# Layer-1 preparation in three stages a round, the shared expert ahead of the stacks, and the rank from sums

## The chip, the cores and the metric

The kernel runs on one core of a Trainium2 chip. The metric is the time of one execution on the device in microseconds (us), the median of several. The core has five engines with instruction queues of their own: TensorE (PE, with its weight loads as PEld), VectorE (DVE), ScalarE (ACT), GpSimd (POOL) and SyncE (SP, which here only issues transfers). The queues meet through semaphores that are written by hand.

## The reference

Two layers act on `x` of 2048 tokens by 128; each adds attention times a gate to the stream. The gate of a layer is the SiLU of a mixture of experts.

```python
xn = _layernorm(x)
s = _L0_attn_ref(xn, ...)          # 16 heads, causal, then a windowed one
g = _silu(_L0_ffn_ref(xn, ...))    # 8 experts, 2 a token, one shared
x = x + s * g
xn = _layernorm(x)
s = _L1_attn_ref(xn, ...)          # 8 heads of 16, softmax over all tokens
g = _silu(_L1_ffn_ref(xn, ...))    # gate weights over 8 experts, top 2, shared expert
x = x + s * g
```

In layer 1, `q`, `k` and `v` are products of `xn` with a folded weight of 128x384 plus a bias, the router gives nine columns of logits (eight experts and the gate of the shared expert), an expert is `silu(g) * u` of width 176 and a projection down, and the shared expert is two such halves of 176 for all tokens.

## The kernel before

The 2048 tokens are 16 tiles of 128, in `NG` = 4 groups of 512. Everything around the change is ordered by hand: each engine's program is written out, and the semaphore counts tie them.

**Preparation of layer 1** (`act_prep1`, `pe_prep1`, `dve_prep1`) runs in five rounds. Round r does the front half of group r (the new `x`, its layer norm on VectorE, transposes and the projections on TensorE, the copy of the transposed group by ScalarE) and, mixed into it, the back half of group r-1: `q` and `k` are split into three bf16 parts each (`h` by ScalarE at L1496, a difference on VectorE at L1560, `m` by ScalarE at L1498, a difference at L1566), 24 transposes bring them to PSUM (L1532), and ScalarE copies them out to `pT` (L1515).

**The stacks.** For each group SP writes `pT` to DRAM (`parts_dram`, L1602), waits until it has landed, and reads it back in twelve transfers (L1607) that lay the products' parts under each other in `stack`. A layer-1 score is then one bf16 product of 98 rows. ScalarE may overwrite `pT` only when the group before has been written out: `wait_past(act, S.scr, 32 * b)`.

**Shared expert.** Eight steps k (two halves by four groups) of `up1` (three matmuls of 512 columns), `silu1` on ScalarE, `mult1` on VectorE, `down1` of the step before (sixteen matmuls), and `moe_add` on VectorE, which needs the shared expert's gate. Beside each step TensorE computes some of the "early maxima": 128 products of 512 columns from the stacks (L1249) whose maximum VectorE reduces (L1266); `SHARED_MAX` says how many stand before each step. What the shared expert leaves of the 128 is spread over the 42 steps of the block stage.

**Routing.** `route_logits`, `route_probs`, `route_top`, `route_gates` (VectorE) choose two experts for each token; `pe_rank` counts on TensorE, for each token and expert, how many tokens before it chose the expert; `dve_slots` (parts 0 to 5) turns that into slots and signals `slot`. GpSimd then scatters the rows of `xn` into expert order in 32 indirect transfers (L1965). When they have landed, SP fetches blocks of 128 rows (L1439), and the **block stage** (`b1_pe`, `b1_act`, `b1_dve`) computes 39 blocks. Layer 1's attention follows. Layer 0 has the same routing, in the middle of its attention; its `pe_rank` is issued between two score products.

TensorE may not start the shared expert before its wait for all stacks:

```python
pe.wait_ge(s_stk1, 2 * len(PRODUCTS1) * 16 * NG)
for k in range(2 * NG):
    if k == 1:
        pe_rank(pe, R1, MC, 3)
```

## Time and profile before

| | |
|---|---|
| median of 3 runs | 1307.16 us (1303.27 to 1307.4) |
| profiled execution, its time | 1304.16 us |
| its span, first to last instruction | 1302.4 us |
| TensorE busy | 1037.4 us (80%) |
| ScalarE busy | 811.6 us (62%) |
| VectorE busy | 697.6 us (54%) |
| GpSimd busy | 166.0 us (13%) |
| mean granted TensorE clock | 0.899 |

A busy share is a mean over stages with different limits, so that the table says only that no engine is full. What limits a stage is read from who waits for whom in it. Times inside the execution count from the start of the span. Preparation of layer 1 runs from about 650 to 718 us, the shared expert from 753 to 822, the block stage from 829 to 923, and layer 1's attention from there to the end.

### The profile page before, as it was taken

To read this page: it belongs to the slowest core of one execution; us is meant where nothing else is said; L and a number is where in the kernel's file an instruction comes from. 1 tells how busy PE (TensorE), PEld (TensorE's weight loads), DVE (VectorE), ACT (ScalarE), POOL (GpSimd) and SP (SyncE) were. 2 spreads that over 40 slices of the span, in tenths; PEclk is the share of its full clock that TensorE was granted. 3 is DMA by queue.
4 is the path that set the end of the run, shared out by engine and by line. 5 is a ranking of instruction groups with operands and counts; after the bars stand their busy time and mean duration, and the time that the engine had idled before them with its cause. 6 is when DMAs were issued, how large, how long until landed. Compare 5 with 4: busy or idle time off the path is not lost.

```text
span 1302.4 us, 21331 instructions
## 1 busy us (share of the span) xinstructions
PE 1037.4 (80%) x7662; PEld 513.8 (39%) x7662; DVE 697.6 (54%) x1435; ACT 811.6 (62%) x1115; POOL 166.0 (13%) x147
## 2 busy tenths in 40 slices
PE   4767888888887777698644088688899998999998
PEld 3643242221217677665433055577322222222211
DVE  5555533121112333367756238698788887888601
ACT  5567969999994555465535111244566666666797
POOL 1000005400000000053520006200481000000000
PEclk9888989999999887857857578899899999999999
DMA  6000001200005544410009902366210000000000
GB/s 182 1 1 1 2 1 35 70 1 1 1 1 178 161 142 134 137 56 17 18 9 136 138 10 64 124 200 190 59 37 1 1 1 1 1 1 1 2 17 17
DMA packets 69552, 69.94 MB, mean 54 GB/s; under 512 B 8880, under 2 KB 55888, under 8 KB 69456
## 3 DMA queue, kind: packets, MB, share of 16 engines
q1 hardware_dynamic: 65296, 60.25, 18.0%
q0 software_dynamic: 4096, 8.40, 2.1%
q8 instruction: 60, 0.98, 0.3%
q14 instruction: 36, 0.29, 0.1%
q10 hardware_dynamic: 64, 0.01, 0.0%
HBM read 52.50 MB, written 16.06 MB: 53 GB/s over the span
## 4 chain that ended last, share of the span: by engine, by line
PE 50%; ACT 18%; DVE 13%; issue 10%; DMA 5%; POOL 2%; SPq 2%; ACTq 0%; DVEq 0%; POOLq 0%
ACT sb_ring L1999 9%; PE ps L1324 8%; PE ps L1249 7%; PE ps L1307 7%; PE ps L684 5%; DMA sb_xs<-xs_dram 2%; POOL xs_dram L1965 2%; DVE sb_mxp L1258 2%; PE ps L1070 2%; DVE sb_mxp L1266 2%; PE ps L795 2%; PE ps L1079 2%; DVE sb_ring L671 1%; DMA parts_dram<-sb_pT 1%; PE ps L940 1%
## 5 line engine op out<-in xcount | busy, mean ns | idle before, releaser
L1316 ACT ACTIVATE sb_ring<-ps 128x1024 f32<-128x1024 f32 x256 | 249.1, 1021 | 106.3 <-PE ps L1307 105.4
L1999 ACT ACTIVATE sb_ring<-ps 128x1024 f32<-128x1024 f32 (+1 forms) x288 | 255.4, 1029 | 26.2 <-PE ps L684 15.9
L1258 DVE TENSOR_REDUCE sb_mxp<-ps 128x512 f32 (+1 forms) x384 | 241.3, 684 | 55.6 <-PE ps L1249 55.6
L1249 PE MATMUL ps<-sb_stack 96*128 96x512 bf16 x512 | 186.2, 392 | 18.7 <-DVE sb_mxp L1266 10.9
L684 PE MATMUL ps<-sb_ring,sb_v_all 128*32 128x512 f32 (+3 forms) x1280 | 149.5, 548 | 17.7 <-DVE sb_ring L671 16.7
L1307 PE MATMUL ps<-sb_stack 98*128 98x512 bf16 x512 | 152.3, 384 | 11.1 <-DVE sb_mxp L1258 6.0
L1324 PE MATMUL ps<-sb_ring,sb_v_all 128*32 128x512 f32 x1024 | 138.1, 611 | 0.0
L658 PE MATMUL ps<-sb_stack 32*128 32x512 f16 (+3 forms) x640 | 93.3, 360 | 23.7 <-ACT sb_ring L1999 13.5
L1266 DVE TENSOR_REDUCE sb_mxp<-ps 128x1 f32<-128x512 f32 x128 | 82.5, 686 | 49.9 <-PE ps L1249 48.0
L1249 PEld LDWEIGHTS ps<-sb_stack 96*128 96x128 bf16 x512 | 45.6, 99 | 161.0 <-DVE sb_mxp L1258 107.5
L715 DVE COPY sb_oT<-ps 128x512 f32<-128x512 f32 x16 | 11.1, 691 | 151.0 <-PE ps L684 151.0
L658 PEld LDWEIGHTS ps<-sb_stack 32*128 32x128 f16 x640 | 24.6, 92 | 147.6 <-ACT sb_ring L1999 140.0
L1957 POOL DMA_INDIRECT sb_xnT_all<-ys_dram,sb_idx x32 | 36.8, 1149 | 346.4 <-DMA ys_dram<-sb_ys 308.7
L1307 PEld LDWEIGHTS ps<-sb_stack 98*128 98x128 bf16 x512 | 45.4, 99 | 84.9 <-ACT sb_ring L1316 39.7
L671 DVE TENSOR_TENSOR sb_ring<-sb_ring,sb_tri 128x256 f32<-128x256 f32 (+1 forms) x96 | 48.0, 513 | 53.7 <-ACT sb_ring L1999 52.5
L782 ACT ACTIVATE sb_ring<-ps 128x640 f32<-128x640 f32 (+1 forms) x64 | 44.0, 697 | 27.4 <-PE ps L770 27.3
L1948 POOL DMA_INDIRECT xs_dram<-sb_s_all,sb_idx x32 | 31.7, 990 | 209.8 <-DVEq L1037 200.3
L1193 PE MATMUL ps<-sb_xnT_all,sb_wup 128*128 128x512 f32 (+1 forms) x48 | 30.1, 714 | 34.1 <-DMA sb_stack<-parts_dram 33.3
L788 DVE TENSOR_TENSOR sb_ring<-sb_ring,sb_band 128x640 f32<-128x640 f32 (+1 forms) x64 | 50.3, 811 | 10.1 <-ACT sb_ring L782 9.1
L1203 ACT ACTIVATE sb_ring<-ps 128x512 f32<-128x512 f32 x8 | 4.8, 597 | 75.0 <-PE ps L1193 75.0
L1103 DVE COPY sb_ys<-ps 128x128 f32<-128x128 f32 x39 | 11.3, 290 | 73.9 <-PE ps L1079 73.9
L684 PEld LDWEIGHTS ps<-sb_ring,sb_v_all 128*32 128x32 f32 x1280 | 27.6, 109 | 59.0 <-issue 29.8
(246 smaller groups left out, 1495.8 us busy)
## 6 DMA issues: line engine op xcount, KB each, us to landing
sb_stack<-parts_dram SPq DMA_DIRECT2D x48, 128.0 KB, 6.6
sb_wup<-in_up SPq DMA_DIRECT2D x21, 256.0 KB, 2.6
sb_wdn<-in_dn SPq DMA_DIRECT2D x21, 256.0 KB, 3.0
sb_ring<-in_up SPq DMA_DIRECT2D x19, 256.0 KB, 2.6
sb_ring<-in_dn SPq DMA_DIRECT2D x19, 256.0 KB, 3.1
parts_dram<-sb_pT SPq DMA_DIRECT2D x8, 384.0 KB, 6.0
...
```

The costliest lines, as they stand in the source:

```text
L658: last = PE_.matmul(ps[:, 2 * (h % 3) + j % 2, at:at + w], k0s[0][KS0 * j:KS0 * (j + 1), kv, bass.ts(kb, P)], q0s[0][KS0 * j:KS0 * (j + 1) ...
L671: V.tensor_tensor(p, p, tri[:, :].unsqueeze(1).unsqueeze(1).broadcast_to([P, 2, s, P]), ALU.mult)\
L684: last = PE_.matmul(ps[32 * h:32 * h + 32, bank, q0:GT], v_all[:, kb, kv, :], ring[:, 2 * par + h // 2, x:x + w], start=first, stop=last_s ...
L782: S_.activation(ring[:, m, 0:4 * w].rearrange("p (b q) -> p b q", b=2), ps[:, b:b + 2, 0:2 * w], ACT.Exp, scale=EXP0).then_inc(AL.prob, 1)
L788: V.tensor_tensor(p, p, band[:, 0:w].unsqueeze(1).broadcast_to([P, 4, w]), ALU.mult).then_inc(al_msk, 1)
L1249: PE_.matmul(ps[:, bank, :], q1s[0:KS1, ds(hd + h0, 1), q0 + P * t:q0 + P * (t + 1)].rearrange("p o q -> p (o q)"), k1s[0:KS1, ds(hd + h0, ...
L1258: V.tensor_reduce(mxp[:, u % 2, ds(4 * hd + t, 1), kc:kc + 1], ps[:, max_bank(t, kc, spare)[0], :].unsqueeze(1), AX.X, ALU.max).then_inc(M ...
L1266: V.tensor_reduce(mxp[:, p // 64, p % 64 // 4:p % 64 // 4 + 1, p % 4:p % 4 + 1], ps[:, 6 + p % 2, :].unsqueeze(1), AX.X, ALU.max).then_inc ...
L1307: last = PE_.matmul(ps[:, h, :], k1s[0:KM1, h0 + h, ds(P * kb, P)], q1s[0:KM1, h0 + h, q0:q0 + GT], start=True, stop=True)
L1316: S_.activation(ring[:, 2 * par + w, :], ps[:, 2 * w:2 * w + 2, :].rearrange("p b n -> p (b n)"), ACT.Exp, scale=float(HD1) ** -0.5).then_ ...
L1324: last = PE_.matmul(ps[32 * h:32 * h + 32, bank, :], v_all[:, n % NKB, h0 + h, :], ring[:, 2 * par + w, (h % 2) * GT:(h % 2 + 1) * GT], st ...
L1999: S_.activation(ring[:, 2 * par + u, 0:2 * w].rearrange("p (h q) -> p h q", h=2), ps[:, 2 * ((2 * n + u) % 3):2 * ((2 * n + u) % 3) + 2, 0 ...
```

## The change

1. Preparation runs in six rounds of three stages. Round r does the norm of group r, the transposes, projections and router of group r-1, and the splitting of group r-2.
2. The wait for all stacks moves from before step 0 of the shared expert to before step 5. `SHARED_MAX` gives no early maxima to steps 0 to 4 and 8, 8 and 14 to steps 5, 6 and 7 (30 in place of 33).
3. `route_probs` and `route_top` follow `mult1` of step 0 and `route_gates` that of step 1, where all came ahead of step 0; `pe_rank` moves from ahead of step 1 to behind `up1` of step 2; `dve_slots` parts 0 to 4 stand in step 2 and part 5 in step 3.
4. In both layers the rank comes from sums that VectorE makes first: six new operations in `route_gates`, and `pe_rank` has four matmuls where it had 33.

```diff
+        def tiles_before(x, back):
+
+            lo = 768 + 192 * x + E0 * (8 - back)
+            return rr[:, lo:lo + P].rearrange("p (t e) -> p t e", t=NT)
...
+            link(V.memset(rr[:, 2 * 384:3 * 384], 0.0))
+            link(V.tensor_copy(tiles_before(0, 0), sel[:, :, :]))
+            for i in range(4):
+                link(V.tensor_tensor(tiles_before((i + 1) % 2, 0), tiles_before(i % 2, 0), tiles_before(i % 2, 1 << i),
+                                     ALU.add))
...
-        R0_STEPS, R1_STEPS = 8 + 2 * NT, 11 + 2 * NT
+        R0_STEPS, R1_STEPS = 14 + 2 * NT, 17 + 2 * NT
...
-            for s in range(1, NT):
-                PE_.matmul(ps[:, bank, s * E0:P], ones[:, :], flat[:, 0:P - s * E0], start=False, stop=(s == NT - 1),
-                           skip_group_check=True)
-            for t in range(NT):
-                PE_.matmul(ps[:, bank, P:P + E0], ones[:, :], sel[:, t, :], start=(t == 0), stop=(t == NT - 1),
-                           skip_group_check=True)
+            up_to = rr[:, 768 + 7 * E0:768 + 24 * E0]
+            PE_.matmul(ps[:, bank, 0:P], ones[:, :], up_to[:, 0:P], start=False, stop=True, skip_group_check=True)
+            PE_.matmul(ps[:, bank, P:P + E0], ones[:, :], up_to[:, P:P + E0], start=True, stop=True,
...
-        SHARED_MAX = (0, 2, 4, 6, 9, 15, 21, 27, 33)
+        SHARED_MAX = (0, 0, 0, 0, 0, 0, 8, 16, 30)
...
-        def act_prep1(act, f, b):
+        def act_prep1(act, a, m, b):
+            if m is not None:
+                act_xnT(act, NG + m, m)
             if b is not None:
                 act.wait_ge(S.qkvc, 2 * (2 * NG + b) + 2)
                 wait_past(act, S.pT, b)
                 S_.activation(parts1[:, :, 0, :], qkv_st[:, :, 0:2 * P], ACT.Copy).then_inc(S.h, 1)
+            if a is not None:
+                act.wait_ge(S.cen, NG + a + 1)
+                S_.activation(sq_ln, cen, ACT.Square).then_inc(S.sq, 1)
+            if b is not None:
                 act.wait_ge(S.r1, b + 1)
                 S_.activation(parts1[:, :, 1, :], res1, ACT.Copy).then_inc(S.m, 1)
-            if f is not None:
-                n = NG + f
-                act.wait_ge(S.cen, n + 1)
-                S_.activation(sq_ln, cen, ACT.Square).then_inc(S.sq, 1)
-                act.wait_ge(S.var, n + 1)
+            if a is not None:
+                act.wait_ge(S.var, NG + a + 1)
                 act_root(STAT4, S.std)
             if b is not None:
                 S_.activation(v_all[:, ds(TPG * b, TPG), :, 0:HD1],
                               qkv_st[:, :, 2 * P:3 * P].rearrange("p t (h d) -> p t h d", d=HD1),
                               ACT.Copy).then_inc(S.vc, 1)
-            if f is not None:
-                act_xnT(act, n, f)
+            if m is not None:
+                act.wait_ge(S.lg, NG + m + 1)
+                S_.activation(lg[:, ds(TPG * m, TPG), :],
+                              ps[:, 0, 0:TPG * (E0 + 1)].rearrange("p (t e) -> p t e", t=TPG),
+                              ACT.Copy).then_inc(S.lgc, 1)
...
+        def dve_prep1(dve, a, m, b):
+            link = Chain(dve, S.dch, NG * (KF0[0] + KF0[1] + 2 * KB0) + (0 if a is None else a) * KF1)
+            if a is not None:
+                dve.wait_ge(S.xn, NG + a)
+                link(V.tensor_tensor(cen, grp(s_all, a), grp(acc, a), ALU.mult))
+                link(V.tensor_tensor(cen, grp(x_all, a), cen, ALU.add))
+                dve_centre(dve, link, cen, keep=grp(x_all, a))
             if b is not None:
                 dve.wait_ge(S.h, b + 1)
                 V.tensor_tensor(res1, qkv_st[:, :, 0:2 * P], parts1[:, :, 0, :], ALU.subtract).then_inc(S.r1, 1)
-            if f is not None:
-                dve_centre(dve, link, cen, keep=grp(x_all, f))
+            if a is not None:
+                dve.wait_ge(S.sq, NG + a + 1)
+                mean_square(link, sq_ln, STAT4, 1.0 / P, LN_EPS, S.var)
             if b is not None:
                 dve.wait_ge(S.m, b + 1)
                 dve.wait_ge(S.r1, b + 1)
                 V.tensor_tensor(parts1[:, :, 2, :], res1, parts1[:, :, 1, :], ALU.subtract).then_inc(S.l, 1)
-            if f is not None:
-                dve.wait_ge(S.sq, n + 1)
-                mean_square(link, sq_ln, STAT4, 1.0 / P, LN_EPS, S.var)
-                dve_xn(dve, link, n, grp(s_all, f))
-                wait_past(dve, S.h, f)
+            if a is not None:
+                dve.wait_ge(S.std, NG + a + 1)
+                link(V.reciprocal(st4[:, 0, :], st4[:, 2, :]))
+                V.tensor_tensor(grp(s_all, a), cen, over(st4[:, 0, :], P), ALU.mult).then_inc(S.xn, 1)
+                assert link.k == KF1
+            if m is not None:
+                n = NG + m
+                wait_past(dve, S.h, m)
                 dve.wait_ge(S.vc, n + NG)
                 for t in range(TPG):
                     if t % 2 == 0:
-                        dve.wait_ge(S.qkv, 2 * NG + 2 * f + 1 + t // 2)
+                        dve.wait_ge(S.qkv, 2 * NG + 2 * m + 1 + t // 2)
                     last = V.tensor_tensor(qkv_st[:, t, :], ps[:, B1[t], 0:3 * P], bias1[:, :], ALU.add)
                 last.then_inc(S.qkvc, 2)
-                dve.wait_ge(S.qkvc, 2 * (n + NG) + 2)
-                assert link.k == KF1
+
+        def rounds1():
+
+            inside = lambda x: x if 0 <= x < NG else None
+            return [(inside(r), inside(r - 1), inside(r - 2)) for r in range(NG + 2)]
...
-            pe.wait_ge(s_stk1, 2 * len(PRODUCTS1) * 16 * NG)
             for k in range(2 * NG):
                 e, g = k // NG, k % NG
-                if k == 1:
-                    pe_rank(pe, R1, MC, 3)
+                if k == 5:
+                    pe.wait_ge(s_stk1, 2 * len(PRODUCTS1) * 16 * NG)
...
+                if k == 2:
+                    pe_rank(pe, R1, MC, 3)
...
-            route_probs(dve, R1)
-            route_top(dve, R1)
-            route_gates(dve, R1, True)
...
+                if k == 0:
+                    route_probs(dve, R1)
+                    route_top(dve, R1)
+                if k == 1:
+                    route_gates(dve, R1, True)
+                for part in {2: (0, 1, 2, 3, 4), 3: (5,)}.get(k, ()):
```

**VectorE, a full round of preparation** (here `sb_ring` holds the centred group, `sb_s_all` the normed one, `sb_qkv_st` the projections). Before:

```order
L1557 TENSOR_TENSOR sb_ring<-sb_x_all,sb_ring 128x512
L1560 TENSOR_TENSOR sb_rr<-sb_qkv_st,sb_parts 128x1024
L400 TENSOR_REDUCE sb_st<-sb_ring 128x4
L402 COPY sb_x_all<-sb_ring 128x512
L404 TENSOR_SCALAR sb_st<-sb_st 128x4
L405 TENSOR_TENSOR sb_ring<-sb_ring,sb_st 128x512
L1566 TENSOR_TENSOR sb_parts<-sb_rr,sb_parts 128x4x256
L392 TENSOR_REDUCE sb_st<-sb_ring 128x4
L393 TENSOR_SCALAR sb_st<-sb_st 128x4
L410 RECIPROCAL sb_st<-sb_st 128x4
L412 TENSOR_TENSOR sb_s_all<-sb_ring,sb_st 128x512
L1576 TENSOR_TENSOR sb_qkv_st<-ps,sb_bias 128x384 x4
```

Of the change (the round with the norm of group 3, the projections of group 2, the splitting of group 1):

```order
L1566 TENSOR_TENSOR sb_ring<-sb_x_all,sb_ring 128x512
L400 TENSOR_REDUCE sb_st<-sb_ring 128x4
L402 COPY sb_x_all<-sb_ring 128x512
L404 TENSOR_SCALAR sb_st<-sb_st 128x4
L405 TENSOR_TENSOR sb_ring<-sb_ring,sb_st 128x512
L1570 TENSOR_TENSOR sb_rr<-sb_qkv_st,sb_parts 128x1024
L392 TENSOR_REDUCE sb_st<-sb_ring 128x4
L393 TENSOR_SCALAR sb_st<-sb_st 128x4
L1577 TENSOR_TENSOR sb_parts<-sb_rr,sb_parts 128x4x256
L1580 RECIPROCAL sb_st<-sb_st 128x4
L1581 TENSOR_TENSOR sb_s_all<-sb_ring,sb_st 128x512
L1590 TENSOR_TENSOR sb_qkv_st<-ps,sb_bias 128x384 x4
```

The rows are nearly the same ones. What has moved is the group that each belongs to: L1581 writes the normed group that the next round projects, and L1590 reads projections of the group normed a round earlier, where L1576 read those of the group normed just above it.

**ScalarE, the same place.** Before:

```order
L1496 ACTIVATE sb_parts<-sb_qkv_st 128x4x256
L1498 ACTIVATE sb_parts<-sb_rr 128x4x256
L1502 ACTIVATE sb_ring<-sb_ring 128x512
L396 ACTIVATE sb_st<-sb_st 128x4
L1506 ACTIVATE sb_v_all<-sb_qkv_st 128x32x16
L562 ACTIVATE sb_aT_st<-ps 128x512
L564 ACTIVATE sb_xnT_all<-sb_aT_st 128x512
L1515 ACTIVATE sb_pT<-ps 128x1536 x2
L1520 ACTIVATE sb_lg<-ps 128x36
```

Of the change:

```order
L562 ACTIVATE sb_aT_st<-ps 128x512
L564 ACTIVATE sb_xnT_all<-sb_aT_st 128x512
L1506 ACTIVATE sb_parts<-sb_qkv_st 128x4x256
L1509 ACTIVATE sb_ring<-sb_ring 128x512
L1512 ACTIVATE sb_parts<-sb_rr 128x4x256
L396 ACTIVATE sb_st<-sb_st 128x4
L1517 ACTIVATE sb_v_all<-sb_qkv_st 128x32x16
L1522 ACTIVATE sb_lg<-ps 128x36
L1529 ACTIVATE sb_pT<-ps 128x1536 x2
```

The two copies of the transposed group (L562, L564) have moved from behind the norm's square root to the round's head, and the copy-out of the parts (L1529, before L1515) has stayed at its end.

**TensorE, the shared expert's first steps** (L1193, then L1201, is `up1`; L893, then L903, `down1`; L1249 an early maximum; L979 to L986, then L989 to L994, the rank). Before:

```order
L1193 MATMUL ps<-sb_xnT_all,sb_wup 128x512
L1249 MATMUL ps<-sb_stack 128x512
L1193 MATMUL ps<-sb_xnT_all,sb_wup 128x512
L1249 MATMUL ps<-sb_stack 128x512
L1193 MATMUL ps<-sb_xnT_all,sb_wup 112x512
L979 MATMUL ps<-sb_sel,sb_tri 128x128
L981 MATMUL ps<-sb_sel,sb_ones 128x120
L981 MATMUL ps<-sb_sel,sb_ones 128x112
...
L984 MATMUL ps<-sb_sel,sb_ones 128x8 x16
L986 MATMUL ps<-sb_tri,sb_ones 128x128
L1193 MATMUL ps<-sb_xnT_all,sb_wup 128x512
```

Of the change:

```order
L1201 MATMUL ps<-sb_xnT_all,sb_wup 128x512 x2
L1201 MATMUL ps<-sb_xnT_all,sb_wup 112x512
L1201 MATMUL ps<-sb_xnT_all,sb_wup 128x512 x2
L1201 MATMUL ps<-sb_xnT_all,sb_wup 112x512
L903 MATMUL ps<-sb_wdn,sb_ring 128x128 x8
L1201 MATMUL ps<-sb_xnT_all,sb_wup 128x512 x2
L1201 MATMUL ps<-sb_xnT_all,sb_wup 112x512
L989 MATMUL ps<-sb_sel,sb_tri 128x128
L991 MATMUL ps<-sb_rr,sb_ones 128x128
L992 MATMUL ps<-sb_rr,sb_ones 128x8
L994 MATMUL ps<-sb_tri,sb_ones 128x128
L903 MATMUL ps<-sb_wdn,sb_ring 128x128 x8
```

The maxima between the first products are gone, the rank stands one step later and has four matmuls.

## Rows read from the trace of the kernel before

**Rows 1.** Waits from 645 to 760 us: total, times, longest.

```profile
PE ps L1193 <- DMA sb_stack<-parts_dram: 33.3, 1, 33.3
```

**Rows 2.** Timeline of SP's queue from 676 us: start, us, line, operation.

```profile
685.71 6.58 SPq L1607 DMA_DIRECT2D sb_stack<-parts_dram  x12
...
720.76 6.31 SPq L1607 DMA_DIRECT2D sb_stack<-parts_dram  x12
...
738.04 6.30 SPq L1607 DMA_DIRECT2D sb_stack<-parts_dram  x12
```

**Rows 3.** Timeline of ScalarE from 676 us; in brackets idle before, releaser.

```profile
679.30 2.77 ACT L1515 ACTIVATE sb_pT<-ps 128x1536 bf16<-128x1536 bf16 x2
...
720.67 2.79 ACT L1515 ACTIVATE sb_pT<-ps 128x1536 bf16<-128x1536 bf16 x2 [4.30 <-DMA parts_dram<-sb_pT]
```

**Rows 4.** Timeline of one preparation round, all engines.

```profile
701.41 1.06 ACT L1498 ACTIVATE sb_parts<-sb_rr 128x1024 bf16<-128x1024 f32 x1 [1.65 <-DVE sb_rr L1560]
...
703.16 1.22 DVE L1566 TENSOR_TENSOR sb_parts<-sb_rr,sb_parts 128x1024 bf16<-128x1024 f32 x1
...
704.43 2.74 PE L1532 MATMUL ps<-sb_identb,sb_parts 128*128 128x128 bf16 x24 [6.03 <-DVE sb_parts L1566]
...
707.78 0.60 ACT L562 ACTIVATE sb_aT_st<-ps 128x512 f32<-128x512 f32 x1 [1.85 <-PE ps L417]
```

**Rows 5.** Chain that ended last, 640 to 960 us: start, us, what.

```profile
753.17 2.04 PE ps L1193 x2
755.64 1.71 PE ps L1193 x2
...
785.50 1.01 POOL xs_dram L1965
```

**Rows 6.** The same chain in the block stage.

```profile
829.19 0.45 PE ps L1372
...
836.61 1.88 DVE sb_mxp L1266 x3
...
865.38 2.81 DMA sb_xs<-xs_dram
```

**Rows 7.** Timeline, VectorE's routing and TensorE's projection down.

```profile
725.24 0.29 DVE L853 TENSOR_REDUCE sb_rs<-sb_lg 128x16 f32<-128x128 f32 x1 [5.52 <-ACT sb_lg L884]
...
731.00 0.18 DVE L877 COPY sb_gates<-sb_gates 128x16 f32<-128x16 f32 x1
...
774.18 0.29 DVE L1006 COPY sb_rr<-ps 128x128 f32<-128x128 f32 x1
...
784.49 0.18 DVE L1036 CAST sb_eblk<-sb_rr 128x39 int32<-128x39 f32 x1
...
787.07 3.62 PE L893 MATMUL ps<-sb_wdn,sb_ring 128*128 128x128 f32 x16
```

**Rows 8.** Timeline, the products of `mult1` in two steps that follow each other.

```profile
795.61 1.40 DVE L1213 TENSOR_TENSOR sb_ring<-sb_ring,ps 128x512 f32<-128x512 f32 x2
...
802.50 1.40 DVE L1213 TENSOR_TENSOR sb_ring<-sb_ring,ps 128x512 f32<-128x512 f32 x2
```

**Rows 9.** Busy us of PE, PEld, DVE, ACT, POOL; granted clock, DMA share.

```profile
753.00:759.00 6.00, 5.83 (x9) 2.43 (x10) 1.88 (x3) 0.60 (x1) 0.00 (x0) 0.54 0.01 1
```

**Rows 10.** Timeline of layer 0's attention around its rank.

```profile
147.98 0.69 DVE L715 COPY sb_oT<-ps 128x512 f32<-128x512 f32 x1 [4.66 <-PE ps L684]
...
161.28 0.69 DVE L715 COPY sb_oT<-ps 128x512 f32<-128x512 f32 x1 [1.90 <-PE ps L684]
...
172.61 0.49 PE L979 MATMUL ps<-sb_sel,sb_tri 128*128 128x128 f32 x2
...
176.21 5.12 PE L984 MATMUL ps<-sb_sel,sb_ones 128*128 128x8 f32 x32
...
182.53 1.02 ACT L1999 ACTIVATE sb_ring<-ps 128x1024 f32<-128x1024 f32 x1 [8.54 <-PE ps L658]
...
184.43 0.69 DVE L715 COPY sb_oT<-ps 128x512 f32<-128x512 f32 x1 [14.51 <-PE ps L684]
```

More of the change, by code:

```diff
@@ L1667, in act_tail @@
             S_.activation(acc[:, :, :], acc[:, :, :], ACT.Silu).then_inc(s_silu, 1)
[L1668 to L1669 removed]
+            for a, m, b in rounds1():
+                act_prep1(act, a, m, b)
             route_act(act, R1, True)
@@ L1733, in pe_tail @@
             pe.wait_ge(AL.oT, NT)
-            for r in range(NG + 1):
-                pe_prep1(pe, *round_of(r))
+            for a, m, b in rounds1():
+                pe_prep1(pe, m, b)
             pe.wait_ge(S.pTc, 2 * NG)
```

47 lines of the change are left out of this document (17 added, 30 removed).

## Prediction

> **What bounds the kernel now.** I read first the waits between the end of layer 0 and the shared expert. One stands out: TensorE waits 33.3 us at L1193 for `sb_stack<-parts_dram` [rows 1], the first matmul of the shared expert waiting for the last transfer of the stacks. Then SP's queue, to see whether the stacks could come sooner. The twelve transfers of groups 0, 2 and 3 are issued at 685.71, 720.76 and 738.04 [rows 2]: two groups take 35.05 us (17.53 each), the next 17.28, and the last lands at 753.17, 15.1 us after its first issue. The pitch is the same while the engines prepare groups and while they stand idle, and equals those 15.1 us plus some 2.4 for the write of the next group that queues behind. So from 685.7 on the transfers, not the rounds, set the stacks' end. ScalarE shows it too: the copy-out of group 3 waited 4.30 us for the write of group 2 and began at 720.67 [rows 3], 41.4 us after that of group 0 at 679.30.
>
> Then the chain that ended last. From the shared expert's start at 753.17 it leads over rank and slots to the first scatter at 785.50 [rows 5], and to the first transpose of the block stage at 829.19 [rows 6]. The 43.7 us between are 32 indirect transfers and the fetch behind them, and TensorE has run out of shared expert before they end. So layer 1's end hangs on when the **slots** are ready, and these hang on a shared expert that waits for stacks which the rank has no use for.
>
> Last, layer 0's attention around its own rank. It is paced by ScalarE; a set ends with L715 at 147.98, 161.28 and 184.43 [rows 10]: 13.30 us without the rank, 23.15 with it. 9.85 us are the rank's, and ScalarE stood idle for 8.54 of them.
>
> **The change, part by part.**
>
> *Three stages a round.* The same operations run in both orders. What counts is the first copy-out, since the transfers go by pitch from there. In the new order group 0 is split in the third round. The additions that end the second one stand behind the norm of group 1 and end at about 669.9, 1.1 us later than before (the timeline has them end at 668.75). Then come the norm of group 2 up to its centring (3.4), the first difference (1.22), m (1.06), the second difference (1.22) and 24 transposes (2.74) [rows 4], with 0.2 for handing over: 679.7, against 679.30. Full rounds become shorter, since the copies of L562 and L564, h, m, both differences, the transposes and the copy-out make a ring of 11.6 us, but that gives nothing: group 1 must be out only before 700, and the copy-outs of groups 2 and 3 are gated by the writes ahead of them at +24 and +41.4. So the last copy-out ends at 679.7 + 41.4 + 2.8 = 723.8, and the stacks land at 753.5, as before. Value 0; bounds: -1.5, and +6.4 if a transposed group still comes in ScalarE's way between m and the copy-out, as from 701.41 to 707.78 [rows 4].
>
> *No wait for the stacks.* TensorE starts at 723.8 in place of 753.17. It has stood idle, so it starts at the lower clock: 0.54 of full in the first six us of before [rows 9], a pair of records at 1.71 us [rows 5], sixteen matmuls down at 3.62 [rows 7]. At that clock `up1` takes 4.7 and a step with `down1` 8.3; without maxima beside it TensorE reaches the end of `up1` of step 2 at 723.8 + 4.7 + 8.3 + 4.7 = 741.5, and the rank of four matmuls ends at 743.3 (eight records; the first two take 0.49 in layer 0 [rows 10], I take 1.8 at the low clock). VectorE gets there at the same time: `mult1` of step 0 ends at 729.9, then come probabilities, top and gates (725.24 to 731.18, 5.9 [rows 7]), the six new operations (0.29 for 128x128 [rows 7], a wider memset; 2.0 in all), two `mult1` of 1.40 [rows 8] and an addition of 1.1, which is 741.7, and with the wait for the third `silu1` 742.9. Slots: parts 0 to 4 stood between 774.18 and 784.67 [rows 7], 10.5 us, of which 3.6 are an addition, two maxima and a product that stand elsewhere now; 6.9 us from 743.3 is 750.2. The scatter began 0.8 behind, so 751.0 here, and the block stage 43.7 later at **794.7**, in place of 829.19: **34.5 us** gained. If the clock were high at once, VectorE's sum would rule and the scatter begin at 749.5; with hitches on both engines I allow 753. What waits behind the rank on TensorE is only `down1` of step 1.
>
> *Can the shared expert end before the scatter?* Steps 3 and 4 follow at 5.8 us each once the clock is up; VectorE ends step 4 at 758.5. Step 5 finds the stacks landed at 753.5 (three us before it asks). A step with six maxima took 802.50 - 795.61 = 6.89 us [rows 8], VectorE's pace; a maximum costs it 1.88 / 3 = 0.63 [rows 6]. So eight take 8.15, fourteen 11.9: 758.5 + 8.15 + 8.15 + 11.9 = 786.7, and 788.4 with the last addition. That is 6.3 us of cover; beyond it each us is lost.
>
> *Three more maxima in the block stage.* 98 in place of 95, 0.63 each, 1.9 us where VectorE sets the pace. For about half of the stage the chain runs over fetched rows instead (865.38, 2.81 us [rows 6]). I take **-0.9**, bounds 0 and -1.9.
>
> *Layer 0's rank.* From 172.61 to the score behind it, TensorE spent 9.27 us on 66 records, 5.12 of them on the 32 that sum over single tiles [rows 10]. Eight are left: 0.33 for the first pair, as much for the second, 0.3 and 0.7 for the others, 1.7 in all. ScalarE has 0.7 of that covered by what it still holds (9.27 less 8.54), so that about 1.0 of the 9.85 stays, and 0.1 for VectorE, which had 1.90 idle ahead of 161.28 [rows 10] and gets 2.0 more to do. The lower clock behind the rank may stay: the gain lies between 7.6 and 8.9, and I take **8.4**. Eight columns cost here as much as 128, 0.16 us a record: the weight load is paid, not the columns. The Trainium skill (TensorE: Matmul & The Clock Gate, "LDWEIGHTS") says that a load's time follows the number of weight columns, and gives a figure by which one of 128 takes about 107 ns; 58 records fewer would then be 6.2 us, an estimate from that page, against 7.6 by the rows, and the rows decide.
>
> **The sum.** 34.5 - 0.9 + 8.4 = 42.0 us. The profiled execution took 1304.16, 1.8 us more than its span, which stays. 1304.16 - 42.0 = 1262.2. The runs of before lie at 1303.27, 1307.16 and 1307.4; the mean of these and the profiled one is 1305.5, from which 42.0 gives **1263.5**.
>
> **Rivals.**
>
> *The shared expert ends last* (10%). The cover of 6.3 us is an estimate over five steps; four of them with a hitch of 2 to 3 us take it away, and with 5 us more the block stage starts at 799.7: 1268.5. For it speaks that VectorE has routing, slots and additions in steps 1 to 3; against it, that the maxima can't be slower than the rows.
>
> *Group 0 comes late* (6%). If both rounds ahead of the first copy-out keep the 6.4 us between m and L562 [rows 4], everything behind it moves by 12.8: 1276.3. Against it: L562 now stands at a round's head and waits for a group that was normed a round earlier.
>
> *Layer 0's gain is hidden* (3%), behind something else on ScalarE: 1263.5 + 8.4 = 1272. The 8.54 idle us of ScalarE speak against it.
>
> *The transfers slow down beside the shared expert: slower than before* (2%). From 723.8 to 753.5 all engines now work where they stood idle, and the first scatters may meet the last stacks. Step 5 then waits. Behind the landing come 28.2 us of steps and 1.7 of the last addition; with the 8.4 of layer 0 the kernel is slower only if the stacks land after 829.2 + 8.4 - 0.9 - 29.9 = 806.8, that is 53 us late, the pitch of the last two groups more than doubled. The pitch of 17.53 beside busy engines and 17.28 beside idle ones [rows 2] speaks against it. With a landing at 812 the time would be 1310.7. The Trainium skill (DMA: Bandwidth & Descriptors, "SWDGE vs HWDGE vs iDMA") says that a transfer engine takes turns between the queues that GpSimd and SP feed; by that rule the scatter would slow the stacks from 751.0 on, but at that time only 2.5 us of them are left.
>
> That the change doesn't do what it says is no case of weight: the waits are moved in plain sight. The likeliest case has 76%, and 3% are for what I don't see.
>
> **Chances and range.** The range takes in the scatter's bounds (749.5 to 753), the copy-out's bounds in part (-1.5 and +3), 0 to -1.9 for the maxima, 7.6 to 8.9 for layer 0, the spread of the runs (2 us either way) and the second case: 1256 to 1271. Faster by over 0.3% (3.9 us, about what a measurement of this kernel tells from no change) 97%, within it 1%, slower 2%.
>
> **What would show it.** In the changed profile: the first copy-out at 679.7 less the 8.4 of layer 0 (671.3), a pitch of 17.4 in SP's queue, the last copy-out waiting for its write, TensorE's first L1201 at 715.4, no wait for stacks ahead of step 5, the scatter at 742.6, the block stage at 786.3. In layer 0 a set of 14.3 us where 23.15 was, ScalarE idle about 1 us there. I am wrong if the block stage's first transpose waits for the last addition and not for fetched rows, if SP's pitch grows beside the shared expert, or if the first copy-out comes more than 3 us late.

## The result and the profile after

| | before | after |
|---|---|---|
| median | 1306.93 us (4 runs, 1303.27 to 1307.4) | 1255.93 us (4 runs, 1251.54 to 1260.91) |
| ratio after / before | | 0.9617, 95% interval 0.9574 to 0.9659 |
| profiled execution, its span | 1304.16, 1302.4 us | 1257.89, 1255.4 us |
| TensorE, ScalarE, VectorE busy | 1037.4, 811.6, 697.6 us | 1018.5, 810.8, 699.5 us |
| mean granted clock | 0.899 | 0.915 |

The kernel is faster by 51.0 us (3.8%) in the medians and by 46.3 us in the profiled pair. A second measurement of the changed kernel, on the chip on which its parts were measured (below), gave 0.9652 (0.9634 to 0.967), which is 45.5 us on 1306.9. The forecast was a gain of 42.0 us, from 1305.5 to 1263.5, with a range of 1256 to 1271. The first median lies at the lower edge of that range (0.07 us below 1256), the second, 1261.4 by its ratio, well inside.

Of the waits from 630 to 745 us (total, times, longest), the 33.3 us for the stacks [rows 1] are gone. TensorE now waits for the last copy-out, and the rank for the gates:

```profile
PE ps L1201 <- ACT sb_pT L1529: 10.7, 1, 10.7
PE ps L989 <- DVEq L888: 4.1, 1, 4.1
```

The timeline of SP's queue, the reads of groups 0 to 3, answers to [rows 2]:

```profile
672.26 6.58 SPq L1624 DMA_DIRECT2D sb_stack<-parts_dram  x12
689.41 6.31 SPq L1624 DMA_DIRECT2D sb_stack<-parts_dram  x12
707.39 6.31 SPq L1624 DMA_DIRECT2D sb_stack<-parts_dram  x12
724.89 6.30 SPq L1624 DMA_DIRECT2D sb_stack<-parts_dram  x12
```

The pitch is 17.15, 17.98 and 17.50 us, where it was 17.55, 17.50 and 17.28. TensorE works from 710 us on, and the fourth set landed at 740.90, 16.0 us after its first issue. With TensorE idle it took 15.0 in the kernel before and 14.9 to 15.7 in three runs below; with TensorE at work, 15.1 to 15.8 in eight. If a busy TensorE slows the transfers, it is by less than 1 us a set. ScalarE's copy-outs of groups 0, 1 and 3 answer to [rows 3]:

```profile
665.84 2.79 ACT L1529 ACTIVATE sb_pT<-ps 128x1536 bf16<-128x1536 bf16 x2 [3.29 <-PE ps L1557]
675.94 2.79 ACT L1529 ACTIVATE sb_pT<-ps 128x1536 bf16<-128x1536 bf16 x2 [1.20 <-PE ps L1557]
...
707.30 2.79 ACT L1529 ACTIVATE sb_pT<-ps 128x1536 bf16<-128x1536 bf16 x2 [11.38 <-DMA parts_dram<-sb_pT]
```

Groups 0 and 1 are 10.1 us apart, the last one waits 11.38 us for a write and stands 41.5 us behind the first. Then TensorE's timeline in the shared expert, which answers to [rows 5, 7]:

```profile
710.15 7.57 PE L1201 MATMUL ps<-sb_xnT_all,sb_wup 128*128 128x512 f32 x12 [10.69 <-ACT sb_pT L1529]
717.55 1.95 PE L903 MATMUL ps<-sb_wdn,sb_ring 128*128 128x128 f32 x16
...
726.16 0.80 PE L989 MATMUL ps<-sb_sel,sb_tri 128*128 128x128 f32 x2 [4.08 <-DVEq L888]
...
728.03 3.62 PE L903 MATMUL ps<-sb_wdn,sb_ring 128*128 128x128 f32 x16
```

It starts 43 us earlier than at 753.17. Sixteen matmuls of L903 take 1.95 us at the full clock (2.4 GHz) and 3.62 at half (1.2 GHz). The windows (busy us of PE, PEld, DVE, ACT, POOL; granted clock, DMA share, GB/s) show where the clock rose and fell:

```profile
714.00:716.00 2.00, 2.00 (x5) 0.76 (x5) 0.89 (x2) 1.15 (x2) 0.00 (x0) 0.87 1.14 114
724.00:726.00 2.00, 0.00 (x0) 0.00 (x0) 1.76 (x8) 0.00 (x0) 0.00 (x0) 0.69 0.06 6
```

It rose some 4.5 us behind TensorE's start, and it fell again while TensorE stood idle before the rank.

VectorE's products and maxima in steps 5 to 7, and the last addition, answer to [rows 8]:

```profile
745.43 1.40 DVE L1221 TENSOR_TENSOR sb_ring<-sb_ring,ps 128x512 f32<-128x512 f32 x2
...
753.07 1.40 DVE L1221 TENSOR_TENSOR sb_ring<-sb_ring,ps 128x512 f32<-128x512 f32 x2
...
762.14 7.11 DVE L1274 TENSOR_REDUCE sb_mxp<-ps 128x1 f32<-128x512 f32 x11
...
771.97 1.13 DVE L920 SCALAR_TENSOR_TENSOR sb_acc<-ps,sb_gates,sb_acc 128x128 f32<-128x128 f32 x4 [1.56 <-PE ps L903]
```

The chain that ended last runs over the scatter and the fetch, as in [rows 5, 6]:

```profile
736.32 1.01 POOL xs_dram L1983
...
775.53 2.23 DMA xs_dram<-sb_s_all,sb_idx
777.78 2.22 DMA sb_xs<-xs_dram
```

and TensorE's first transpose of the block stage waited for these rows, 8.21 us. The row at 741.08 is the first product of step 5, the step that must have the stacks: they had landed 0.2 us before it, and it waited for nothing.

```profile
741.08 1.02 PE L1201 MATMUL ps<-sb_xnT_all,sb_wup 128*128 128x512 f32 x2
...
780.14 0.45 PE L1380 MATMUL ps<-sb_ident,sb_xs 128*128 128x128 f32 x1 [8.21 <-DMA sb_xs<-xs_dram]
```

Layer 0's attention around its rank, VectorE's copies, answers to [rows 10]:

```profile
148.30 0.69 DVE L715 COPY sb_oT<-ps 128x512 f32<-128x512 f32 x1 [4.66 <-PE ps L684]
162.02 0.69 DVE L715 COPY sb_oT<-ps 128x512 f32<-128x512 f32 x1 [0.23 <-DVE sb_rr L881]
175.90 0.69 DVE L715 COPY sb_oT<-ps 128x512 f32<-128x512 f32 x1 [5.24 <-PE ps L684]
```

The set with the rank takes 13.88 us instead of 23.15; the one before it 13.72 instead of 13.30, since the copy now waits for the new sums.

**Where the 47.0 us of span went.** Both traces cut at the same instructions:

| stretch | before | after | gain |
|---|---|---|---|
| first instruction to the copy at 148 us | 147.98 | 148.30 | -0.3 |
| from there to the end of layer 0's attention | 243.94 | 235.09 | 8.85 |
| on to layer 0's last SiLU (unchanged code) | 255.72 | 251.00 | 4.7 |
| first square of layer 1's preparation to TensorE's start | 94.75 | 64.98 | 29.8 |
| TensorE's start to the first scatter | 32.33 | 26.17 | 6.2 |
| scatter to ScalarE's first copy in the block stage | 44.17 | 44.30 | -0.1 |
| from there to the first exponential of layer 1's attention | 95.20 | 97.30 | -2.1 |
| layer 1's attention | 377.5 | 377.5 | 0 |

### The profile page after: what moved, and what is told of

The parts are those of the page before. It is cut to its first block, busy times and chain, and to the rows that moved or that the text cites. A ratio compares the mean times of both kernels' runs of the same rounds, so it can differ in the third digit from the quotient of the medians.

```text
span 1255.4 us, 21104 instructions
## 1 busy us (share of the span) xinstructions
PE 1018.5 (81%) x7546; PEld 495.1 (39%) x7546; DVE 699.5 (56%) x1447; ACT 810.8 (65%) x1115; POOL 166.2 (13%) x147
## 4 chain that ended last, share of the span: by engine, by line
PE 48%; ACT 19%; DVE 16%; issue 9%; DMA 5%; POOL 2%; SPq 1%; ACTq 0%; DVEq 0%; POOLq 0%
ACT sb_ring L2017 9%; PE ps L1332 9%; PE ps L1257 8%; PE ps L1315 8%; PE ps L684 5%; POOL xs_dram L1983 2%; PE ps L1078 2%; DVE sb_mxp L1266 2%; DVE sb_mxp L1274 2%; PE ps L795 2%; DMA sb_xs<-xs_dram 2%; DMA parts_dram<-sb_pT 2%; PE ps L1087 2%; DVE sb_ring L671 2%; PE ps L950 1%
## 5 line engine op out<-in xcount | busy, mean ns | idle before, releaser
L684 PE MATMUL ps<-sb_ring,sb_v_all 128*32 128x512 f32 (+3 forms) x1280 | 148.6, 546 | 18.2 <-DVE sb_ring L671 17.2
L1966 POOL DMA_INDIRECT xs_dram<-sb_s_all,sb_idx x32 | 31.7, 990 | 201.2 <-DVEq L1045 191.8
L684 PEld LDWEIGHTS ps<-sb_ring,sb_v_all 128*32 128x32 f32 x1280 | 27.5, 109 | 59.0 <-issue 29.4
L795 PE MATMUL ps<-sb_ring,sb_v_all 128*32 128x128 f32 x512 | 34.9, 358 | 12.2 <-DVE sb_ring L788 12.0
L1983 POOL DMA_INDIRECT xs_dram<-sb_s_all,sb_idx x32 | 30.7, 960 | 100.9 <-DVEq L1045 91.5
```

The costliest lines, as they stand in the source:

```text
L684: last = PE_.matmul(ps[32 * h:32 * h + 32, bank, q0:GT], v_all[:, kb, kv, :], ring[:, 2 * par + h // 2, x:x + w], start=first, stop=last_s ...
L795: last = PE_.matmul(ps[32 * ct:32 * ct + 32, 4 + par, m * P:(m + 1) * P], v_all[:, t, HKV + kv, :], ring[:, m, at:at + P], start=(tile0 an ...
L1983: G_.indirect_dma_start(xs_dram, bass.IndirectOffsetOnAxis(ap=idx[:, k, t:t + 1], axis=0), s_all[:, t, :], None).then_inc(MC.scat, 16)
```

## Experiments

Theory: the change gains in layer 0's attention (the rank) and ahead of the scatter (the stack wait, and the rank again), and the rounds are worth nothing. Rivals: the rounds have a value of their own; the rank's records are hidden in layer 1; the 4.7 us in unchanged code come with the rank. All kernels were timed in five rounds beside the kernel before, and are compared by ratio; us are of 1306.9. "L0 attention" and "rest of L0" are the lengths of layer 0's two stretches, as in the table above. The last four columns are landmarks of each profile, counted from layer 1's first square: TensorE's start of the shared expert, the first scatter, ScalarE's first copy in the block stage, and the first exponential of layer 1's attention.

| kernel | ratio (95%) | L0 attention | rest of L0 | TensorE starts | scatter | block stage | attention |
|---|---|---|---|---|---|---|---|
| before | 1 | 243.9 | 255.7 | 94.8 | 127.1 | 171.3 | 266.5 |
| rank only | 0.9851 (0.9826 to 0.9876) | 235.1 | 250.9 | 94.2 | 117.0 | 161.2 | 256.7 |
| rounds only | 1.0012 (1.0000 to 1.0025) | 244.2 | 255.3 | 95.3 | 127.3 | 171.6 | 264.3 |
| shared expert only | 0.9816 (0.9798 to 0.9834) | 243.9 | 255.8 | 64.4 | 99.9 | 144.1 | 239.9 |
| whole change, first trace | 0.9617 (0.9574 to 0.9659) | 235.1 | 251.0 | 65.0 | 91.2 | 135.5 | 232.8 |
| whole change, again | 0.9652 (0.9634 to 0.9670) | 235.1 | 254.2 | 65.7 | 91.6 | 136.0 | 231.7 |
| stack wait put back | 0.9868 (0.9840 to 0.9895) | 235.1 | 257.2 | 94.5 | 121.1 | 165.5 | 259.7 |
| old rank in layer 0 | 0.9747 (0.9722 to 0.9773) | 244.7 | 255.2 | 64.9 | 91.1 | 135.3 | 230.8 |
| wide products in layer 0 | 0.9714 (0.9691 to 0.9737) | 242.8 | 250.0 | 64.6 | 91.0 | 135.4 | 233.2 |
| 43 maxima early | 0.9679 (0.9651 to 0.9707) | 235.1 | 254.2 | 64.6 | 91.1 | 136.8 | 230.4 |
| early routing | 0.9579 (0.9554 to 0.9605) | 235.1 | 250.6 | 64.3 | 72.2 | 127.3 | 222.3 |
| early routing, 20 maxima | 0.9564 (0.9538 to 0.9590) | 235.1 | 254.1 | 64.0 | 71.8 | 122.4 | 219.9 |
| early routing, wait at step 6 | 0.9513 (0.9485 to 0.9542) | 235.1 | 254.1 | 64.2 | 72.1 | 116.6 | 214.2 |

**The rank alone.** The kernel before with `tiles_before`, the six operations and the four matmuls:

```diff
-            for s in range(1, NT):
-                PE_.matmul(ps[:, bank, s * E0:P], ones[:, :], flat[:, 0:P - s * E0], ...
+            PE_.matmul(ps[:, bank, 0:P], ones[:, :], up_to[:, 0:P], start=False, stop=True, ...
```

> The kernel before with the rank from sums alone, in both layers. My terms: in layer 0's attention a set of 23.15 us becomes 13.9 (8.5 us gained); in layer 1 TensorE's 66 records between 758.90 and 767.11 (8.2 us at the lower clock) become 8 (about 2.2, as the changed kernel showed at that clock), and everything behind them, slots and scatter included, comes 6 us sooner. Sum 14.5: 1292.4 us against 1306.9. Open is a third piece: the changed kernel gained 4.7 us more between layer 0's attention and layer 1's preparation, where no instruction differs, at other granted clocks. Theory A (the earlier arrival shifts that stretch against TensorE's clock, so it comes with the rank): 19 us gained, 1288. Theory B (it is chance from run to run): 14.5 gained, and the granted clocks from 392 to 530 us as in the kernel before.

Measured: 19.5 us gained. In the profile the two parts of layer 0 gave 8.8 and 4.8, and layer 1 gave 10.1 ahead of the scatter, not 6; that execution was the fastest of six, so that its stretches add up to more than the median shows. TensorE's timeline from the rank on:

```profile
744.62 0.39 PE L989 MATMUL ps<-sb_sel,sb_tri 128*128 128x128 f32 x2
744.84 0.39 PE L991 MATMUL ps<-sb_rr,sb_ones 128*128 128x128 f32 x2
745.07 0.29 PE L992 MATMUL ps<-sb_rr,sb_ones 128*128 128x8 f32 x2
745.21 0.47 PE L994 MATMUL ps<-sb_tri,sb_ones 128*128 128x128 f32 x2
```

The rank stands 6 us behind TensorE's start, the clock has just risen (granted 0.87 from 744 to 746 us), and the next product follows 0.9 us later, where it followed 8.2 us later in the kernel before. Behind it the clock stays up (granted 1.00 from 746 us on), where it had fallen to half from 765 to 772. The working had taken the rank's time in both kernels as one at half clock; 7.3 us of the 10.1 are the rank itself, the other 3 mostly the clock behind it.

**The rounds alone.** Only the three preparation functions and `rounds1`:

```diff
-            for r in range(NG + 1):
-                dve_prep1(dve, *round_of(r))
+            for a, m, b in rounds1():
+                dve_prep1(dve, a, m, b)
```

> The kernel before with the three-stage rounds alone. My term was 0: the first copy-out of parts within 0.5 us of 679.30 and the stacks at the transfers' pitch from there, so the stacks land at 753 and the time stays at 1306.9, within 1 us. Rival: the rounds are worth something by themselves, since the changed kernel's rounds took 10 to 11 us and its first copy-out came only 0.2 later than in the old order: then the time falls by at least 2 us. In layer 0 nothing differs, so theory A of the rank's run expects no gain between 392 and 645 us here; theory B may show some.

Measured: 1.6 us slower (0 to 3.3), within the 0.3% that a measurement can't tell; the rival falls. Nor do the rounds help where the wait is gone: with the old ones TensorE starts the shared expert at 64.4 (next run), with the new ones at 64.0 to 65.7. ScalarE's copy-outs of groups 0, 1 and 3 show where the shorter rounds went:

```profile
677.99 2.79 ACT L1521 ACTIVATE sb_pT<-ps 128x1536 bf16<-128x1536 bf16 x2 [3.26 <-PE ps L1549]
688.09 2.79 ACT L1521 ACTIVATE sb_pT<-ps 128x1536 bf16<-128x1536 bf16 x2 [1.20 <-PE ps L1549]
...
720.22 2.79 ACT L1521 ACTIVATE sb_pT<-ps 128x1536 bf16<-128x1536 bf16 x2 [10.44 <-DMA parts_dram<-sb_pT]
```

Group 1 is out 10.1 us behind group 0 (15.98 in the old order), and then ScalarE waits 10.44 us for a write where it had waited 4.30 [rows 3]. The first copy-out stands 20.6 us behind the first square (20.9 before), the last one 42.2 behind the first (41.4). What the rounds save is spent in front of the transfers.

**The shared expert alone.** The stack wait, `SHARED_MAX` and the order of the routing, with old rounds and rank:

```diff
-            pe.wait_ge(s_stk1, 2 * len(PRODUCTS1) * 16 * NG)
             for k in range(2 * NG):
+                if k == 5:
+                    pe.wait_ge(s_stk1, 2 * len(PRODUCTS1) * 16 * NG)
```

> The kernel before with the shared expert ahead of the stacks alone (routing, slots and early maxima moved as in the change), old rounds and old rank. From the changed kernel's trace layer 1 gained 35.8 us up to the block stage. The old rank costs it 5.5 us more on TensorE at the lower clock behind the gates, and VectorE is spared six operations (2 us): 3.5 us less gain, 32.3; the block stage gives back 2.1. Sum 30.2: 1276.7 us. Rival: the rank's 66 records are hidden there, since VectorE has additions and products to do meanwhile: then 34 gained, 1273. The stack's transfers stay at a pitch of 17.4 us beside a busy TensorE, and step 5 does not wait for them.

Measured: 24.0 us gained, less than both numbers. TensorE starts 30.3 us sooner, as in the whole change, but the scatter is only 27.2 us sooner, against 35.9. The old rank on TensorE's timeline says why:

```profile
738.60 0.49 PE L979 MATMUL ps<-sb_sel,sb_tri 128*128 128x128 f32 x2 [1.99 <-DVEq L878]
738.93 5.77 PE L981 MATMUL ps<-sb_sel,sb_ones 128*128 128x120 f32 x30
744.55 6.97 PE L984 MATMUL ps<-sb_sel,sb_ones 128*128 128x8 f32 x32
751.38 0.77 PE L986 MATMUL ps<-sb_tri,sb_ones 128*128 128x128 f32 x2
```

13.3 us from 738.60 to 751.94, from the rank's first record to the next product, almost all at half clock (granted 0.50 from 740 to 756 us), and VectorE's slots waited 11.11 us for it. The rank's records were not hidden; they cost more in the new place than in the old one, where two thirds of them had run at the full clock (758.90 to 767.11, 8.2 us).

**The whole once more.**

> The changed kernel once more, on the chip of its three parts. The parts should add up: 14.5 + 0 + 30.2 = 44.7 us, and 2 more because the six sums and the four matmuls are on one path only in the whole; with theory A's 4.7 the parts add up to 49 to 51, which is what was measured (1306.9 - 1255.9 = 51.0). If they add up to less than the whole by over 3 us, a term is missing that needs two parts together.

Measured: 45.5 us. The parts add up to 19.5 - 1.6 + 24.0 = 41.9, so 3.6 are not in them. In the landmarks the block stage comes 10.0, -0.4 and 27.1 us sooner by the parts, 36.7 in all, and 35.3 to 35.8 in the whole: nothing is missing there. By the expectation's own measure, 3 us, a term would be missing, and in the other direction than it thought of. But the four intervals together leave about 5 us open, and layer 0's second stretch alone differs by 3 us between these traces, so 3.6 us show no such term.

**The stack wait put back.** The same wait, ahead of step 0 again, all else as changed:

> The changed kernel with the wait for all stacks put back ahead of step 0 and nothing else changed. TensorE then starts 94.5 us after the preparation's first square, as in the three kernels with that wait (94.2 to 95.3), in place of 65; the scatter follows 26.2 behind, at 120.7 in place of 91.1, and the fetched rows 44 later, at 165. If the wait is what the change removed, 29.5 us are lost: about 1287. Rival: the shared expert's maxima, which no longer wait, make its last steps shorter, and part is given back: 25 lost.

Measured: 28.2 us lost against the second measurement of the whole change (0.9868 - 0.9652). TensorE and GpSimd:

```profile
745.58 5.46 PE L1201 MATMUL ps<-sb_xnT_all,sb_wup 128*128 128x512 f32 x6 [40.70 <-DMA sb_stack<-parts_dram]
```

```profile
772.22 1.01 POOL L1982 DMA_INDIRECT xs_dram<-sb_s_all,sb_idx  x1 [121.43 <-DVEq L1045]
```

The scatter follows 26.6 us behind TensorE's start, and the block stage 44.3 behind the scatter: 30.0 us later than in the first trace of the whole change. This one wait is the change's main term.

**The old rank in layer 0 alone**, for the 4.7 us in unchanged code:

```diff
+            if R is R0:
+                for s in range(1, NT):
+                    PE_.matmul(ps[:, bank, s * E0:P], ones[:, :], flat[:, 0:P - s * E0], ...
```

> The changed kernel with the 66 records of the old rank in layer 0 alone; layer 1 keeps the sums. The set goes from 13.9 back to 23.15 us: 8.5 lost. Three kernels with the old rank spent 499.5 to 499.7 us from the set before the rank to layer 0's last SiLU, three with the new one 486.0, 486.1 and 489.3, with granted clocks of 0.83 and of 0.88 to 0.89 between 420 and 530 us. Theory A (the clock behind comes with the rank): 499.6 here and a clock of 0.83, so 10 to 13.6 us lost in all. Theory B (chance): 8.5 lost, clock anywhere between.

Measured: 12.4 us lost; layer 0's attention took 9.5 us more, and the whole stretch 499.8. Taken alone, that is what theory A said, except that the granted clock from 420 to 530 us was 0.85 and not 0.83. The wait put back (above), whose layer 0 is the changed kernel's own code, speaks against it: 235.1 + 257.2 = 492.3. Eight kernels with the same code there show 250.6, 250.9, 251.0, four times 254.1 to 254.2, and 257.2 us in the second stretch, in steps of some 3.2 us; four with the old rank show 255.2 to 255.8. The clocks of the 140 us behind the attention (busy us of PE, PEld, DVE, ACT, POOL; clock, DMA share, GB/s), in the first trace of the change and in the one with the wait put back:

```profile
383.40:523.40 140.00, 104.82 (x801) 98.56 (x801) 50.72 (x105) 77.98 (x136) 0.00 (x0) 0.90 0.55 164
```

```profile
383.10:523.10 140.00, 104.47 (x774) 98.73 (x775) 48.91 (x101) 75.37 (x132) 0.00 (x0) 0.85 0.53 159
```

The same code gets through 27 TensorE records less in the same 140 us at the lower mean clock; over the whole second stretch the granted clock was 0.83 and 0.79. So about half of the 4.7 us is which of these values the two profiled executions happened to have: the means are 253.3 and 255.5. Whether the remaining 2.2 us are the change's is open.

**Wide products in layer 0.** Ahead of the new rank, as much TensorE time in another shape:

```diff
+            for _ in range(12 if R is R0 else 0):
+                PE_.matmul(ps[:, bank, 0:3 * P], ones[:, :], xnT_all[:, 0:3 * P], start=True, stop=True, ...
             PE_.matmul(ps[:, bank, 0:P], tri[:, :], flat, start=True, stop=False, skip_group_check=True)
```

> The changed kernel with twelve additional products of 384 columns ahead of layer 0's rank, in the PSUM columns that the rank then writes anyway. They take TensorE 7.7 us at the full clock, about what the old rank's 58 further records took, but with wide columns. The four kernels with the old rank spent 499.4 to 499.8 us from there to the last SiLU, the six with the new one 485.7 to 486.1 or 489.2 to 489.3. Theory A1 (the extra time of 2 to 5 us comes from when the later stages arrive): the set is 22 to 23 us, the stretch 499 to 499.8 again, its granted clock 0.83. Theory A2 (it comes from what the narrow records did to the clock): the set alone is lost, 494.5 to 498, and the clock stays at 0.87 to 0.89.

Measured: 8.1 us lost, the set 21.62 us, the rest of layer 0 250.0 us, the clock from 420 to 530 us 0.89. Both stretches together are 492.8 us, below what either theory gave; the clock is that of A2. A late arrival does not by itself bring the 255 us, which speaks against A1. With one execution, in a stretch that varies by 6 us in the same code, it decides no more than that. The run does show what the old rank did to the clock nearby. The windows of layer 0's attention around the rank, first before, then here:

```profile
148.00:184.00 36.00, 31.69 (x266) 14.86 (x264) 12.75 (x72) 25.20 (x29) 0.00 (x0) 0.92 0.00 1
```

```profile
148.00:184.00 36.00, 31.27 (x242) 11.49 (x234) 14.58 (x79) 25.85 (x30) 0.00 (x0) 1.00 0.01 1
```

With the old rank's records of 8 to 120 columns the clock fell to half from 178 to 185 us; with the twelve products of 384 columns, in 8.01 us of TensorE, it stayed full. The set is 1.5 us shorter than the old one, of which 0.4 us are less work (products and rank took TensorE 8.8 us, the old rank 9.3). The old rank's first thirty records of 8 to 120 columns, all before the clock fell, in the kernel before:

```profile
172.94 3.41 PE L981 MATMUL ps<-sb_sel,sb_ones 128*128 128x120 f32 x30
```

**43 early maxima.**

```diff
-        SHARED_MAX = (0, 0, 0, 0, 0, 0, 8, 16, 30)
+        SHARED_MAX = (0, 0, 0, 0, 0, 0, 8, 16, 43)
```

> The changed kernel with 43 early maxima instead of 30, all 13 more in the last step of the shared expert, where VectorE and TensorE stood idle for some 8 us ahead of the block stage. The cover holds them (13 by 0.65 is 8.4 us against 770.4 to 780), so the block stage begins where it did. It then has 85 maxima in place of 98. My term said that half of the block stage is paced by VectorE, 0.3 us a maximum: 4 us gained. Rival: VectorE paces nearly all of it (the three more maxima cost 2.1 us): 0.63 to 0.7 each, 8 to 9 us gained. If the chain there runs over fetched rows, nothing.

Measured: 0.9679, no gain (3.5 us slower than the changed kernel's second measurement, with intervals that overlap). VectorE's timeline in step 7:

```profile
765.82 16.23 DVE L1274 TENSOR_REDUCE sb_mxp<-ps 128x1 f32<-128x512 f32 x24
```

24 maxima in a row took 16.23 us, 0.68 each, and the block stage began 1.3 us late, behind the last addition. The stage itself took 93.5 us, against a mean of 95.9 in the seven traces with 30 early ones (94.2 to 97.8): 0.2 us a maximum. One trace rules out the 0.63 of the rival (8 us in all), and leaves 0.3 possible, though less likely. At 0.68 us for one maximum, VectorE's maxima do not pace the larger part of that stage.

**Early routing.** Ahead of TensorE's start VectorE stands idle from 699.3 to 714.6 us, ScalarE for 11.38 us and TensorE for 10.69. Here the exponentials stand ahead of the last copy-out, the whole routing behind the last difference, and the rank ahead of the shared expert:

```diff
+                if b == NG - 1:
+                    route_act(act, R1, True)
                 act.wait_ge(S.pT, b + 1)
...
+            route_probs(dve, R1)
+            route_top(dve, R1)
+            route_gates(dve, R1, True)
+            for part in range(5):
+                dve_slots(dve, R1, MC, R1_STEPS, part, 3)
...
+            pe_rank(pe, R1, MC, 3)
             pe.wait_ge(S.pTc, 2 * NG)
```

> The changed kernel with the whole routing in the stretch in which it idles. VectorE had nothing from 699.3 to 714.6, ScalarE waited 11.38 us for the third write, TensorE 10.7. Now the exponentials stand ahead of the last copy-out, VectorE does probabilities, top, gates, sums and slots straight behind the last difference, and the rank stands ahead of the shared expert. Scatter at about 717.3 in place of 736.3, fetched rows at 761. The shared expert's first mult1 comes 2 us later, but its end is set by the maxima behind the stacks (740 to 770.4), so the block stage begins at 769.5: 11 us gained of the 19. Rival: the shared expert, its start delayed by the slots, ends later than before: 5 us gained. Other rival: the scatters meet the last stacks on the transfer engines, the stacks land late and with them the maxima: less than 5, or a loss.

> The same with 20 early maxima instead of 30, 6, 6 and 8 in the last three steps. The shared expert ends at 763.5, about when the fetched rows come (761): 17 us earlier than in the changed kernel, for ten more maxima in the block stage. At 0.3 us each that is 14 us gained in all, at 0.65 each 10.5, the same as with 30 maxima. If the run with 30 is as good, VectorE's total work sets the end and it doesn't matter where the maxima stand.

Measured: 9.5 and 11.5 us faster than the second measurement of the changed kernel. The scatter comes 19 us sooner, as expected, and the fetched rows with it; now the shared expert ends last. Its last products, and the block stage's first transpose behind the last addition (with 30 maxima):

```profile
765.71 3.62 PE L903 MATMUL ps<-sb_wdn,sb_ring 128*128 128x128 f32 x16
...
770.55 0.47 PE L1380 MATMUL ps<-sb_ident,sb_xs 128*128 128x128 f32 x1 [1.22 <-DVE sb_acc L920]
```

A second bound shows in both: TensorE, started at the same time but with the rank already done, comes to step 5 before the stacks have landed, waits, and is back at half clock behind the wait. With 30 maxima, then with 20:

```profile
737.32 2.07 PE L1201 MATMUL ps<-sb_xnT_all,sb_wup 128*128 128x512 f32 x2 [2.49 <-DMA sb_stack<-parts_dram]
```

```profile
742.57 2.08 PE L1201 MATMUL ps<-sb_xnT_all,sb_wup 128*128 128x512 f32 x2 [3.35 <-DMA sb_stack<-parts_dram]
```

**The wait one step later.** As the run with 20 maxima, but without maxima in step 5, and with the wait ahead of step 6:

```diff
-        SHARED_MAX = (0, 0, 0, 0, 0, 0, 6, 12, 20)
+        SHARED_MAX = (0, 0, 0, 0, 0, 0, 0, 8, 20)
-                if k == 5:
+                if k == 6:
```

> The run with early routing and 20 early maxima, and the wait for the stacks ahead of step 6 instead of step 5, with 8 and 12 maxima in steps 6 and 7. There step 5 waited 3.35 us for the stacks, TensorE came back at half clock, and the shared expert ended 6 us behind the fetched rows. Here TensorE reaches step 6 at about 742, when the stacks have landed; steps of 7.6 and 10.8 us and the last projection and addition end the shared expert at 763, fetched rows at 764.7. The block stage begins 116.5 after the first square in place of 122.4: 5 to 6 us gained on that run, about 1240.5. Rival: step 6 waits as step 5 did, and only 1 or 2 us are gained.

Measured: 1241.14 us (1236.07 to 1242.92), 0.9513: the fastest of all and as expected (1240.5), 18 us (1.4%) faster than the changed kernel's second measurement and 64 faster than before. SP's fetch and TensorE's first transpose now nearly meet:

```profile
761.96 0.90 SPq L1447 DMA_DIRECT2D sb_xs<-xs_dram  x2
```

```profile
764.63 0.33 PE L1380 MATMUL ps<-sb_ident,sb_xs 128*128 128x128 f32 x1 [1.41 <-DVE sb_acc L920]
```

## Why the prediction was right, and where it was not

- **What bounds the kernel** (the wait for the stacks ahead of slots that don't need them): right, shown by the wait put back, 28.2 us of the 45.5.
- **Three stages a round, value 0**: right. The first copy-out was predicted 0.4 us later and came 0.2 to 0.5 sooner; the rounds are 10.1 us, and the writes take the difference back.
- **No wait for the stacks, 34.5**: 35.8 in the profiled pair. TensorE's start moved by 29.8 (29.4 predicted), and start to scatter took 26.2 (27.2). The working had the low clock through all of steps 0 to 2; it rose some 4.5 us behind TensorE's start, so that VectorE's gates, not TensorE, set the rank, the second case that the prediction named. VectorE began the slots 18.5 us behind TensorE's start, where the working has 19.5, and 17.9 in that case. The 43.7 us from the first scatter to the first transpose stood at 43.8.
- **Step 5 and the stacks**: this came near to failing. The working had the stacks landed three us before step 5 asks. With the clock up early TensorE asked 0.2 us after the landing (741.08 against 740.90), and 0.7 to 1.5 us after it in four other traces with the same routing. So the wait in front of step 5 cost nothing, but with little room to spare, and in the two runs with early routing that kept it there it cost 2.49 and 3.35 us.
- **The shared expert's cover, 6.3 us**: the last addition ended at 773.10, 7.0 us ahead of the first transpose; TensorE itself waited 8.21 us for rows. A step with eight maxima took 7.64 us, not 8.15.
- **Three more maxima, -0.9**: the profiled pair shows -2.1, but that stage varies by up to 1.9 us either way in the same code. Three traces with 33 early maxima have a mean of 94.5, seven with 30 have 95.9; from 43 (93.5) to 20 (97.4 and 97.7) the price is 0.2 us each. The size can't be read from one pair; by 0.2 of 0.63 VectorE paces about a third of the stage, not half.
- **Layer 0's rank, +8.4**: 8.85 in the profiled pair, 8.8 and 9.5 in the runs that did and undid it alone. The set took 13.88 where 14.3 was forecast, and the set before it 0.42 us more where 0.1 was. The price of 0.16 us a record was not a full-clock price: 13 of the 32 records that it was taken from ran at half clock (178 to 185 us). At the full clock the thirty records in front of them, of 8 to 120 columns, take 3.41 us, 0.11 each (row under the wide products). The Trainium skill (TensorE: Matmul & The Clock Gate, "LDWEIGHTS") gives about 107 ns for a load of 128 columns; at the full clock the distance from record to record agrees, and the prediction should not have set the rule aside. (Each load record itself lasts 192 ns in the trace; neighbours overlap.) 58 records at 0.11 us are 6.4 us. TensorE's time for the rank fell by 8.2 us (9.27 to 1.09), and that of the eight products of L684 behind it from 1.94 to 1.06 us; these further 2.7 us are work that the old kernel did at half clock.
- **The term that was missing**: 4.7 us in layer 0's unchanged code, between 392 and 530 us. The sum takes 42.0 us off measured times of the kernel before and puts all other stretches at no change, without a reason: that step failed, since a stretch that takes 251, 254 or 257 us in the same code can't be taken as constant between two executions. About half of the 4.7 us is chance, and the first median's 51.0 us may hold some of it too; the rest is open (above). With 1.3 us more in layer 1 and 0.4 in layer 0, less 1.2 in the block stage, 0.3 at the start and 0.7 outside the span, it makes up the 4.3 us between 1262.2 and 1257.89. The first median lay 7.6 us below the forecast, the second measurement 2 us.
- **Rivals**: none came in. The transfers beside a busy TensorE kept their pitch, 17.50 us against 17.28, with the last set 1 us longer.
